# Masking the transposed scores of a causal attention block: a GpSimd select on the probabilities in place of mask products on TensorE

## The edit

The mask products of the transposed scores go, and with them the mask tile. After each exponential GpSimd sets the probabilities above the diagonal to zero, in place, and counts `sel`. PV jobs wait for `sel` and stand one step later. On GpSimd the four gathers stand behind selects 1, 2, 4 and 5, and the deviations behind select 7 (counted from 0).

```diff
-            pool.affine_select(out=mask_kq[:, :, :], in_=mask_kq[:, :, :], compare_op=ALU.is_ge, fill=-1e9, base=0,
-                               pattern=[[0, 4], [1, P]], channel_multiplier=-1)
...
+                    def causal(n):
+                        j, part = n // 3, n % 3
+                        keep = pr[:, j % 2, part, :].rearrange("p (g q) -> p g q", q=P if part == 0 else L)[:, :, 0:P]
+                        pool.wait_ge(at["exp"], 12 * b + n + 1)
+                        pool.affine_select(out=keep, in_=keep, compare_op=ALU.is_ge, fill=0.0, base=0,
+                                           pattern=[[0, G if part == 0 else 2], [1, P]], channel_multiplier=-1).then_inc(at["sel"], 1)
...
-                    rows()
-                    if not idle(b):
-                        deviations()
+                    if has(4):
+                        wait(pool, "stats", b + 3)
+                    for n in range(12):
+                        if has(0):
+                            causal(n)
+                        if has(4) and n in (1, 2, 4, 5):
+                            row(n // 4, n % 3 - 1)
+                        if n == 7 and not idle(b):
+                            deviations()
...
                         wait(pe, "exp", 12 * b + n - 1)
-                        if part == 0:
-                            pe.matmul(dst[:, :], ident_b[:, :], mask_kq[:, :, :], start=True, stop=False, skip_group_check=True)
-                        else:
-                            pe.matmul(two(dst)[:, :, 0:P], ident_b[:, :], mask_kq[:, 0:2, :],
-                                      start=True, stop=False, skip_group_check=True)
...
                                 ins = pe.matmul(dst[:, m * P:(m + 1) * P], kT[r, par, g, P:L], qmT[r, g, P:L],
-                                                start=False, stop=True, skip_group_check=True)
+                                                start=True, stop=True, skip_group_check=True)
...
-                    pe.wait_ge(at["exp"], 12 * b + 3 * j + 3)
+                    pe.wait_ge(at["sel"], 12 * b + 3 * j + 3)
...
-                        if scores and n % 3 == 0 and n > 0:
+                        if scores and n % 3 == 1 and n > 1:
                             job_pv(b, par, n // 3 - 1)
```

More of the change, by code:

```diff
@@ L160, in macaron @@
         mask_qk = sb("mask_qk", [P, 4, P], BF16)
-        mask_kq = sb("mask_kq", [P, 4, P], BF16)
         yg = sb("yg", [P, 2, 2, TOPK, D], F32)
@@ L191, in macaron @@
             "xa", "xaT", "xaTc", "qkv", "vtmp", "vext", "rot", "hi", "lo", "qkT", "qkTc", "S", "max",
-            "qmT", "qmTc", "ST", "exp", "PV", "Oc", "OT", "att", "attT", "attTc", "wo", "xadd", "yg0", "yg1", "stats", "dev")}
+            "qmT", "qmTc", "ST", "exp", "sel", "PV", "Oc", "OT", "att", "attT", "attTc", "wo", "xadd", "yg0", "yg1", "stats", "dev")}
         s_xc = [sem(f"s_xc{c}") for c in range(NC)]
@@ L390, in _ @@
             st.did(pool.memset(mask_qk[:, :, :], 0.0))
-            st.did(pool.memset(mask_kq[:, :, :], 0.0))
             pool.memset(q_s[:, :, :, :, :], 0.0)
@@ L420, in turn, with row @@
                 def turn(b, par, has, pair):
[L421 to L428, removed]
+                    def causal(n):
[4 more added lines that the diff above has]
+                                           pattern=[[0, G if part == 0 else 2], [1, P]], channel_multiplier=-1).then_inc(at["sel"], 1)
+                    def row(t, kk):
+                        pool.indirect_dma_start(out=yg[:, par, t, kk, :], out_offset=None, in_=y_rows,
+                                                in_offset=Offset(ap=pos_u[:, 2 * (b + 4) + t, kk:kk + 1], axis=0)
+                                                ).then_inc(yg_sem[par], 16)
                     def deviations():
```

## What the kernel has to compute

```python
q, k, v = (split_heads(x @ W.T) for W in (Wq, Wk, Wv))     # b, 16 heads, 256, 8
q, k = apply_rope(q, cos, sin), apply_rope(k, cos, sin)
scores = einsum('bhqd,bhkd->bhqk', q, k) / sqrt(8)
scores = where(causal, scores, -1e9)
probs = softmax(scores)
attn = einsum('bhqk,bhkd->bhqd', probs, v)                  # then attn @ Wo.T
```

## The kernel as it stood

| | |
|---|---|
| time, median of 3 runs | 864.58 us (858.1 to 866.16) |
| profiled execution: time, span | 864.32 us, 862.5 us |
| start of the projection products (L617) in two turns running | 418.53 and 436.43 us |
| busy of 20 us, from 425 to 445 us: PE, DVE, ACT, POOL | 19.59, 18.47, 13.66, 7.03 us |
| granted clock of PE in that stretch | 1.00 |
| mask products of the transposed scores, 345 to 525 us: L524 x40, L526 x80 | mean 387 ns, 279 ns |

### One profiled run, no edit

One profiled execution on the slowest core, in us unless ns is written; L12 is line 12 of the kernel. 1 busy time (PEld: TensorE's weight loads), 2 busy tenths in 40 slices (PEclk: granted clock), 3 DMA queues, 4 the chain that ended last, 5 costly groups with the idle time before them and its releaser, 6 DMA issues.

```text
span 862.5 us, 19616 instructions
## 1 busy us (share of the span) xinstructions
PE 626.8 (73%) x6653; PEld 425.7 (49%) x6653; DVE 616.8 (72%) x1426; ACT 364.0 (42%) x767; POOL 447.8 (52%) x562
## 2 busy tenths in 40 slices
PE   0401499999717999999999999971187766768830
PEld 0301388888603455554555545450166655656630
DVE  7999378887557588999989998558745544545436
ACT  1630144544302466666766666651033322232214
POOL 5455677777064134343344411211577777777754
PEclk9999999999855699999999999975569999898765
DMA  8060133334210000001001000000011111111229
GB/s 233 1 195 0 35 77 80 87 83 78 46 40 25 2 14 21 20 14 38 14 21 44 14 1 3 25 25 1 6 44 47 53 51 47 53 51 51 53 81 245
DMA packets 48958, 43.52 MB, mean 50 GB/s; under 512 B 6816, under 2 KB 41920, under 8 KB 48864
## 3 DMA queue, kind: packets, MB, share of 16 engines
q0 software_dynamic: 9536, 19.55, 9.6%
q1 hardware_dynamic: 39328, 22.72, 9.3%
HBM read 25.73 MB, written 16.52 MB: 49 GB/s over the span
## 4 chain that ended last, share of the span: by engine, by line
PE 43%; DVE 27%; POOL 14%; issue 8%; DMA 5%; SPq 1%; ACT 1%; DVEq 0%; POOLq 0%; ACTq 0%
POOL y_table L470 7%; POOL xs L464 7%; DVE q_s L949 5%; DVE oh_lo L1163 4%; PE bank L739 4%; PE bank L738 3%; PE bank L543 3%; PE bank L617 3%; PE bank L740 3%; PE bank L724 3%; DMA xs<-xn_table,idx 2%; PE bank L725 2%; PE bank L726 2%; PE bank L567 2%; DVE ln_w L257 2%
## 5 line engine op out<-in xcount | busy, mean ns | idle before, releaser
L872 ACT ACTIVATE hid<-bank,b_c 128x256 f32<-128x256 f32 x312 | 122.5, 475 | 279.6 <-PE bank L726 279.6
L464 POOL DMA_INDIRECT xs<-xn_table,idx x156 | 178.7, 1146 | 57.7 <-issue 38.4
L949 DVE TENSOR_REDUCE q_s<-bank 128x2 f16<-128x512 f32 (+1 forms) x192 | 128.7, 692 | 26.0 <-PE bank L552 16.4
L738 PE MATMUL bank<-w_hl,hid_hl 128*128 x624 | 133.8, 235 | 8.5 <-DVE ys L1216 7.5
L789 ACT ACTIVATE hid<-bank 128x512 f32<-128x512 f32 x192 | 113.1, 595 | 56.1 <-PE bank L540 30.3
L739 PE MATMUL bank<-w_hl,hid_hl 128*128 x624 | 132.2, 235 | 0.1
L740 PE MATMUL bank<-w_hl,hid_hl 128*128 x624 | 131.6, 234 | 0.0
L1200 DVE COPY xT<-bank 128x512 f16<-128x512 f16 x78 | 33.1, 425 | 125.9 <-PE bank L713 125.9
L1209 DVE TENSOR_TENSOR hid_hl<-hid,hid_hl 128x1024 f16<-128x1024 f32 x78 | 95.5, 1225 | 2.7
L724 PE MATMUL bank<-xT,w_hl 128*128 128x256 f16 x312 | 93.5, 300 | 5.2 <-DVE xT L1200 5.1
L725 PE MATMUL bank<-xT,w_hl 128*128 128x256 f16 x312 | 93.0, 298 | 0.0
(11 more groups left out here) (208 smaller groups left out, 1409.5 us busy)
## 6 DMA issues: line engine op xcount, KB each, us to landing
y_table<-ys SPq DMA_DIRECT2D x39, 128.0 KB, 1.8
xn_table<-xn_hl SPq DMA_DIRECT2D x8, 512.0 KB, 5.0
w_hl<-y_table SPq DMA_DIRECT2D x16, 256.0 KB, 5.0
xs<-xn_table,idx POOLq DMA_INDIRECT x156, 2.7
x<-in_L_attn_x SPq DMA_DIRECT2D x4, 512.0 KB, 6.5
stage<-in_L_ffn_W SPq DMA_DIRECT2D x2, 1024.0 KB, 6.9
out<-x SPq DMA_DIRECT2D x8, 256.0 KB, 4.0
y_table<-ys,idx POOLq DMA_INDIRECT x78
```

Source lines behind the costliest of these rows:

```text
L464: pool.indirect_dma_start(out=xs[:, u, h, :], out_offset=None, in_=xn_table, in_offset=Offset(ap=idx[:, j, 0, h:h + 1], axis=0)).then_inc( ...
L738: pe.matmul(dst, hh[0], w[0], start=(ft == 0), stop=False)
L872: ins = act.activation(hid[:, u, ft, :], bank[2 * u + ft // 2][:, (ft % 2) * TILE:(ft % 2 + 1) * TILE], ACT.Gelu_apprx_tanh, bias=b1_c[:, ...
L949: dve.tensor_reduce(dst, bank[n % 2][:, :].rearrange("p (g k) -> p g k", g=ng), AX.X, ALU.max, negate=True).then_inc(at["max"], 1)
```

## Measured

| | before | after |
|---|---|---|
| time, median | 863.46 us (858.1 to 866.16) | 905.87 us (904.58 to 907.52) |
| ratio, 95% interval | | 1.05 (1.0445 to 1.0555) |
| profiled execution: span | 862.5 us | 903.8 us |
| key copies (L1071, after: L1073) in two turns running | 410.70, 428.60: a turn of 17.90 us | 424.63, 444.99: a turn of 20.36 us |
| granted clock of PE, 360 to 500 us | 1.00 | 0.90 |

The change made the kernel 5% slower. The loss lies in the attention: from the first key copies to the end of the last exponential it took 303.0 us before and 344.7 after, 41.7 us more. A steady turn is 2.46 us longer; the first turns after the change took more still (20.7 to 22.6 us up to 404 us).

What follows compares the result with a forecast made beforehand. VectorE was taken to set the pace in most of an attention turn, TensorE sharing the limit. Minus 1.0 plus 1.4 us gave plus 0.2 to 0.4 per turn, 3 to 6 us over 16 turns: 869 us, range 850 to 886.

Steps and rivals of the forecast that it cites:

- Removing the mask products gains about 1.0 us per turn in its first half.: Attention, first half of a turn: without mask products, transposes and score products come earlier, gaining about 1.0 us per turn.
- The limit of 1.14 us: Steady attention turn: the gain cannot exceed VectorE's two long idle times, 0.78 + 0.36 = 1.14 us.
- the sum: Per attention turn: minus 1.0, plus 1.4, so plus 0.2 to 0.4 us; over 16 turns plus 3 to 6 us.
- The selects take 0.635 us and 0.3 to 0.6 at half width, and GpSimd has room.: GpSimd: twelve added selects per turn, 0.635 us at 128x512, 0.3 to 0.6 at half width; they fit in sum.
- The third PV job waits for the ninth select behind the deviations and the turn's end loses 1.4 us.: Turn's end: ninth select ends at 445.7 behind 2.9 us of deviations; key transposes start at 447.0 instead of 445.59.
- In the second half faster products only wait for maxima: Second half of an attention turn: TensorE's faster products only wait for VectorE's maxima; no gain was counted there.
- rival: Other outcomes: slower (0.36), selects half as long again, 885 us; faster (0.25), third PV job not held up, near 849 us.
- The order of the deviations matters most on GpSimd.: GpSimd: order matters more than total work; 2.9 us of deviations between eighth and ninth select delay the third PV job.

## Afterwards

### Why the prediction was wrong

The main cause of the 42 us is TensorE's clock: with the deviations moved, products that only keep TensorE busy gave back 31 of them; moving the deviations on GpSimd had given back the other 11. In the middle of a turn the kernel waits for VectorE, at its end for TensorE. The change took work off TensorE where it waited for VectorE anyway, moved the third PV job out of that stretch, and made it wait for GpSimd. TensorE then stood idle there (1.21 us for a maximum, 1.36 us for a select), its granted clock fell from 1.00 to 0.50 for 3.4 us, and the PV job, the last score step and the key transposes, for which VectorE waits, ran wholly or in part at half rate. Shown: with the deviations moved out of the third PV job's way the kernel took 894 us; with that and eight products that nobody reads in TensorE's waits 863 us, against 861 before, the clock at 1.00, though the PV jobs still waited for their selects. In the turn of the changed kernel the longest idle time of TensorE ahead of the fall was 1.36 us. The Trainium skill's page TensorE: Matmul & The Clock Gate, section A second HAM failure mode: psum-queue depth-cycling, tells of a kernel in which short idle times between groups of products made the clock swing between half and full rate; this trace agrees.

Point by point:

- *Removing the mask products gains about 1.0 us per turn in its first half.* By itself the removal is worth more: with the mask products removed, no select (so that nothing masks the transposed scores) and the PV jobs at their old step, the kernel took 840 us, 2.6% less, a turn of 16.51 us instead of 17.90. The limit of 1.14 us, VectorE's two long idle times, was too low: VectorE was busy 91.95 of 100 us before (400 to 500 us), that is idle for 1.44 us of a turn, short gaps included. In the full change little of the gain was left, and this term of the sum missed too: from the key copies to the tenth maximum a turn took 16.71 us before and 16.36 after, 0.35 less instead of 1.0. The combining of gathered rows took 0.64 us more there (1.89 instead of 1.25), beside a busy GpSimd: it went from 347 to 484 ns on average, while the maxima, which read PSUM, stayed at 690. The Trainium skill's GPSIMD Engine Reference, section Specifications, says that GpSimd shares its SBUF interfaces with VectorE and names contention with VectorE instructions that have two SBUF inputs. The trace agrees: the combining has two. By itself this cost nothing: with all selects on an idle tile and the mask products kept, the combining took 463 ns and the kernel 862 us.
- *The selects take 0.635 us and 0.3 to 0.6 at half width, and GpSimd has room.* Right: 0.643 and 0.413 us.
- *The third PV job waits for the ninth select behind the deviations and the turn's end loses 1.4 us.* The wait is there, and TensorE's idle time in it, 1.36 us, is near the 1.4; but the turn's end lost twice that. From the tenth maximum to the key copies a turn took 1.19 us before and 4.00 after: 2.8 us more. The sum left out that what stands behind the wait runs at half clock: the PV products took 1.29 us to the start of the next score step instead of 0.79, that step 0.86 to the first key transpose instead of 0.54, and the key transposes 1.5 instead of 0.9.
- *In the second half faster products only wait for maxima*, that is, idle time of TensorE costs nothing. This is the step that failed. With no select anywhere, fewer products and later PV jobs took 879 us with the clock at 0.86 (0.50 for 3.4 or 6.8 us of every turn); the later PV jobs with the products kept took 869 at 1.00. The prediction priced waits only, and no rival of it had the clock in it.
- *The order of the deviations matters most on GpSimd.* It is worth 11 of the 42 us, in the first turns and behind the last key copies. In a steady turn it is worth nothing: moved behind the ninth select, the deviations hold up no third PV job, and the turn still takes 20.38 us instead of 20.36. TensorE still idles 1.21 us for a maximum, and its clock falls there for 6.8 us instead of 3.4.

Not settled: how much of the 2.8 us the wait would cost at full clock in the order as changed (TensorE's waits were filled only with the deviations moved), which of GpSimd's operations slows VectorE's, and what that slowing costs where the mask products are gone. Neither the mask products' number put back (896 us) nor the PV jobs at their old step (894 us) held the clock once PV jobs waited for selects; that a gain can be had with selects was not shown.

### What to carry to other kernels

Where the limit passes from one engine to another within a period, work of TensorE in the stretch that waits for another engine may be what keeps its clock up for the stretch that waits for TensorE; before taking it away, look in slices at what stays there, and at what the next PE-bound stretch costs at half clock. A few idle products in the wait test that cheaply (31 us here). A select between exponential and PV product also makes a third engine's order part of that path, so its work can be free (862 us here with all selects made on an idle tile and nothing waiting for them) and its place dear.

### What the hardware showed that was not expected

In steady turns of the changed kernel the clock fell with no idle time of TensorE longer than 1.36 us, and with the deviations moved and twelve products put back in the places of the mask products with none longer than 0.88. It then stayed at 0.50 for 3.4 us of a turn, with the deviations moved alone for 6.8, although TensorE was busy in all of that time. More work was faster: 863 us with eight added products a turn, 894 without. And a wait taken away (1.36 us of a turn, by the moved deviations) left the steady turn as long as it was, since a longer stretch of half clock took its place.
